# Attention's three interleaved streams in another order, with finer router steps

**Profiler page.** How to read it: one execution, slowest core, us unless ns; L and a number is a source line. 1 busy time by engine, 2 the same in 40 slices (tenths; PEclk the granted TensorE clock), 3 DMA queues, 4 the chain that set the end, 5 groups by cost and what they waited for, 6 DMA issues and landing times. The chain is left out here.

```text
span 5496.6 us, 213818 instructions
## 1 busy us (share of the span) xinstructions
PE 4767.6 (87%) x95610; PEld 3360.1 (61%) x95610; DVE 3415.0 (62%) x8105; ACT 2071.1 (38%) x3542; POOL 1417.0 (26%) x1813
## 2 busy tenths in 40 slices
PE   5898888888888888888988887479999999999990
PEld 2455555555555555555555555368888888888880
DVE  6777766776776776677677766244444444444447
ACT  3444444444444444444444443122223223223223
POOL 0011121112112111211111120254545455555540
PEclk9999998899998899988899998589999999999995
DMA  1000000000000000000100000022222232322226
GB/s 33 19 23 24 27 23 20 23 27 24 20 27 27 20 23 27 23 20 23 30 20 23 27 23 19 29 67 52 43 51 42 51 59 35 59 51 42 35 38 248
DMA packets 175113, 205.96 MB, mean 37 GB/s; under 512 B 49810, under 2 KB 159459, under 8 KB 170083
## 3 DMA queue, kind: packets, MB, share of 16 engines
q0 software_dynamic: 67808, 68.78, 8.1%
q1 hardware_dynamic: 104194, 108.11, 6.3%
q10 hardware_dynamic: 2304, 16.78, 0.8%
HBM read 106.00 MB, written 85.48 MB: 35 GB/s over the span
## 5 line engine op out<-in xcount | busy, mean ns | idle before, releaser
L1766 PE MATMUL bank<-w2s,hidden_T 128*128 128x256 f32 x4096 | 894.5, 379 | 0.0
L1766 PEld LDWEIGHTS bank<-w2s,hidden_T 128*128 128x128 f32 x4096 | 778.2, 190 | 105.8
L1497 POOL DMA_INDIRECT sum_rows<-result_rows,block_token x256 | 403.3, 1575 | 618.9 <-DVE result_rows L1617 532.9
L1612 DVE TENSOR_TENSOR result_rows<-bank,b2s 128x512 f32<-128x512 f32 x128 | 88.4, 691 | 535.9 <-PE bank L1766 535.9
L1104 PE MATMUL bank<-xT_and_z_out,ctrlW 128*128 128x512 f32 x768 | 403.0, 651 | 8.1 <-issue 8.1
L1645 ACT ACTIVATE product_one<-bank 128x512 f32<-128x512 f32 x128 | 76.5, 598 | 875.2 <-PE bank L1715 875.2
L188 POOL TENSOR_TENSOR router_folded<-router_exp 128x16 f32<-128x16 f32 x32 | 11.8, 370 | 1476.5 <-ACT router_exp L284 1476.5
L251 POOL TENSOR_TENSOR router_exp<-router_sorted 128x32 f32<-128x32 f32 x32 | 7.6, 239 | 1492.2 <-DVE router_sorted L236 1492.2
L1104 PE MATMUL bank<-np,p20W 128*128 128x512 f32 x768 | 376.5, 619 | 8.1 <-DVE gate L951 2.9
L1715 PE MATMUL bank<-gathered_sums,w_sums 128*128 128x256 f32 x1536 | 374.7, 380 | 8.4 <-DVE product_u L1583 8.4
L1172 PEld LDWEIGHTS bank<-kqi,bd 32*32 32x32 f32 x16384 | 223.5, 111 | 215.7 <-issue 210.7
(11 more groups left out here) (322 smaller groups left out, 9818.4 us busy)
## 6 DMA issues: line engine op xcount, KB each, us to landing
x<-L_attn_hidden SPq DMA_DIRECT2D x33, 512.0 KB, 4.1
out_squares<-L_attn_hidden SPq DMA_DIRECT2D x32, 512.0 KB, 3.8
x_rows<-x SPq DMA_DIRECT2D x32, 512.0 KB, 3.4
sum_rows<-x SPq DMA_DIRECT2D x32, 512.0 KB, 5.2
sums<-sum_rows SPq DMA_DIRECT2D x16, 1024.0 KB, 6.5
out<-sums ACTq DMA_DIRECT2D x16, 1024.0 KB, 5.0
w1s<-L_ffn_w SPq DMA_DIRECT2D x8, 1024.0 KB, 5.1
w2s<-L_ffn_w SPq DMA_DIRECT2D x8, 1024.0 KB, 7.7
```

Of the source, the lines that this page charges most:

```text
L1497: nc.gpsimd.indirect_dma_start(out=acc[:, :], out_offset=bass.IndirectOffsetOnAxis(ap=icur[:, h, j, i:i + 1], axis=0), in_=ysb[:, j, i, :] ...
L1766: ins = nc.tensor.matmul(banks[2 * t][:, i * D:(i + 1) * D], hT[:, j, m, s0:s0 + P], w2s[:, par, m, :], start=m == 0, stop=m == MT - 1)
```

**Starting point.**

| | before |
|---|---|
| median of 3 runs | 5476.42 us (5464.58 to 5479.82) |
| the profiled execution | 5498.4 us, span 5496.6 us |
| TensorE busy (matmul) | 4767.6 us, 87% |
| VectorE busy | 3415.0 us, 62% |
| ScalarE busy | 2071.1 us, 38% |
| GpSimd busy | 1417.0 us, 26% |
| mean granted TensorE clock | 0.920 |

**Reference program.**

```python
def layer(x):                                             # x: (16, 1024, 256)
    p20 = rmsnorm(complex_scan(x))                        # a rotating, decaying scan along time
    q, k, v, dec, beta, gate = split(x @ ctrl_W + ctrl_b)
    q, k, v = (silu(causal_conv4(t)) for t in (q, k, v))
    q, k, v = (t + ramp * p for t, p in zip((q, k, v), split(p20 @ p20c_W)))
    reads = gated_delta_rule(l2norm(q), l2norm(k), v, log_sigmoid(dec), sigmoid(beta))  # recurrence along time
    out = sigmoid(gate) * (concat(rmsnorm(reads), p20) @ out_W + out_b)
    x = layernorm(x + out)
    scores = softmax(x @ wg)                              # 8 experts
    gvals, gidx = top_k(scores, 2)                        # each expert has a fixed capacity
    return layernorm(x + combine(gelu(dispatch(x, gidx) @ w1 + b1) @ w2 + b2, gvals))
```

**Modification.** The three order strings of TensorE, VectorE and ScalarE are written anew. The router's `pick` on VectorE, one step before, becomes three (`sort`, `search`, `choose`), with the same instructions; its wait for `own_ready` moves from the first to the third. On TensorE the router's logits and its counting products become two steps. On ScalarE the router's exponential becomes a step of its own, ahead of the wait for the logits' bank, and the copies of the logits and of the counts become two. No arithmetic is changed, added or taken away.

Read by steps, TensorE's string before puts the mm1 groups in pairs with a step of A between the pairs, and the first two chunks of the recurrence whole ahead of them. The new string splits these two chunks by the F and G products, and has the mm1 groups as 1, 1, 3, then half a chunk, then 2, 1.

```diff
--- before.py
+++ after.py
@@ -224,19 +224,27 @@
                                            pattern=[[1, P]], channel_multiplier=-1))
         pool.dma_start(self.table[TOPK * N:, :].rearrange("(k p) w -> p k w", p=P), self.spare_rows[:, :, :]).then_inc(self.spare_made, 16)
-    def pick(self, dve, u):
-
-        V, j = self.nc.vector, u % 2
+    def sort(self, dve, u):
+
+        V = self.nc.vector
         dve.wait_ge(self.logits_ready, u + 1)
         if u:
             dve.wait_ge(self.shifted, u)
-        if u > 1:
-            dve.wait_ge(self.own_ready, u - 1)
         for b in range(BPU):
             V.max(self.sorted[:, b, :], self.logits[:, b, :]).then_inc(self.sorted_ready, 1)
+
+    def search(self, dve, u):
+
+        V = self.nc.vector
         dve.wait_ge(self.sorted_ready, (u + 1) * BPU)
         for b in range(BPU):
             V.max_index(self.index[:, b, :], self.sorted[:, b, :], self.logits[:, b, :]).then_inc(self.indexed, 1)
+
+    def choose(self, dve, u):
+
+        V, j = self.nc.vector, u % 2
+        if u > 1:
+            dve.wait_ge(self.own_ready, u - 1)
         dve.wait_ge(self.indexed, (u + 1) * BPU)
         own = self.index[:, :, 0:TOPK].rearrange("p b k -> p k b").unsqueeze(3).broadcast_to([P, TOPK, BPU, E])
         every = self.expert[:, :].unsqueeze(1).unsqueeze(1).broadcast_to([P, TOPK, BPU, E])
@@ -464,9 +472,9 @@
         rc = ring("C", order, banks[6:8])
         ORDERS = dict(
-            pe=("ACCBBCCBBBBABBABBABBACCACCACCACCCCACCACC" "ACCCBBCBBABBAABBABBACBBABABABACABC"),
-            dve=("CBCAAAABBBACBBBBBAACBBACBBBBBCBBACBBBBCB" "BCABCBAACCBBBACAAAAAAAAACAACACABCBABAABB" "AABAAA"),
-            act=("ABBBCBBBBCAAAAAACBBCAAAACBCCACCCCBBBBBAB" "ACBAACAAAACAC"),
+            pe=("ACBBCACBCBBABABBBCBBABCACCACCACCCCACCACC" "ACCBBCBABCBBAABBABABBAABCABCAABCBCB"),
+            dve=("CBCAAAABCBABABBAABBBABCBCBBBBBCBBCBBBBBB" "CBCBCCBACBBCCCAAAAAAAACAAAAAAACAAACCACBA" "BBAAABABB"),
+            act=("ABBBBBBCAACBAABBACAABCABCCAAACCCCCBBBBAB" "AAAABCACACACACC"),
             sp="AACC")
         def program(eng, order, A, B, C):
@@ -768,14 +776,17 @@
                         act.wait_ge(rc.filled, rc.full(u, ("x1T", b)))
                         A(half(x1T, b), rc["x1T", b][:, :], ACT.Copy).then_inc(c_act, 1)
                         yield
+                    if u:
+                        router.exponent(act, u - 1)
+                    yield
                     act.wait_ge(rc.filled, rc.full(u, ("lg",)))
                     act.sem_inc(passed, 1)
                     if u:
-                        router.exponent(act, u - 1)
                         act.wait_ge(router.chosen, 2 * u)
                     A(router.logits[:, :, :], rc["lg",][:, 0:BPU * E].rearrange("p (b e) -> p b e", e=E), ACT.Copy).then_inc(c_act, 1)
                     act.wait_ge(c_act, rc.done(u, ("lg",)))
                     act.sem_inc(router.logits_ready, 1)
+                    yield
                     act.wait_ge(rc.filled, rc.full(u, ("ends",)))
                     if u:
                         router.keep_ends(act, rc["ends",][:, 0:TOPK * BPU * E], u - 1).then_inc(c_act, 1)
@@ -1056,9 +1067,11 @@
                     dve.wait_ge(st_ready.sem, st_ready.of(u))
                     dve.sem_inc(passed, 1)
                     V.tensor_copy(here, flat(S_[0]))
-                    if u:
-                        router.pick(dve, u - 1)
-                    yield
+                    yield
+                    for part in (router.sort, router.search, router.choose):
+                        if u:
+                            part(dve, u - 1)
+                        yield
                     for hh in range(2):
                         dve.wait_ge(ors_ready.sem, ors_ready.of(u, hh + 1))
@@ -1319,7 +1333,9 @@
                 st = Steps(dve, steps, 0)
                 st.start(0)
                 flat = lambda t: t[:, :, :].rearrange("p a b -> p (a b)")
-                router.pick(dve, last)
+                router.sort(dve, last)
+                router.search(dve, last)
+                router.choose(dve, last)
                 V.memset(zero[:, :], 0.0).then_inc(zeroed, 1)
                 V.memset(starts[:, :, :], 0.0)
                 V.tensor_tensor(near[:, :, :], router.pos[:, :, :], router.spare[:, :, :], ALU.subtract)
```

**Outcome.** The kernel now needs 1.1% less time.

| | before | after |
|---|---|---|
| median of 4 runs | 5470.59 us (5464.58 to 5479.82) | 5407.68 us (5402.8 to 5419.35) |
| ratio | | 0.9887, 95% interval 0.9863 to 0.991 |
| the profiled execution, span | 5496.6 us | 5401.0 us |
| TensorE busy | 4767.6 us | 4756.3 us |
| mean granted clock | 0.920 | 0.919 |

The account below looks back on a forecast made before the run. TensorE was taken to bound attention, with only its 12% idle time open to change. A tenth off the issue holes, 0.8 us a unit x 32 = 25 us, and nothing for router steps gave 5451 us, range 5390 to 5515 us.

Parts of the forecast that it names:

- The bound: Attention, about 3,400 us: TensorE, busy 878 to 884 of 1000 us, bounds it; only its 12% idle can change.
- which idle time the change would win: Small products on TensorE: waits for issue, 7.5 us a unit, shrink by a tenth, 0.8 us a unit, 25 us.
- the waits for ScalarE and VectorE: TensorE in attention: 70.6 us over 2800 us, 2.6 us a unit; no gain counted from them.
- A dense product lets the instruction stream catch up: TensorE in attention: small products start at once behind a dense one; even alternation decides the 7.5 us a unit.
- both sides of this: TensorE's order: recurrence, Y and M runs split, but mm1 run longer; with new eviction waits possibly 1 us a unit, 5508 us.
- The finer router steps return nothing: Router steps, off TensorE's path: no gain counted from splitting them.
- Direction and range: Whole kernel: 0.5% faster, 5390 to 5515 us; chances faster 0.53, within 0.3% 0.2, slower 0.27.

**Why the time fell, and where the forecast was right and wrong.**

Two tiles and one word are needed here. oT is the normalised output of the recurrence, which TensorE's output projection reads. bd is a tile of 32x32 blocks: VectorE transposes v out of it, then ScalarE writes the inverse matrix into it, and TensorE loads that as weights of the Y products. An issue hole is idle time of TensorE in which the profile shows nothing awaited.

- **Main cause.** The gain comes from a local move on VectorE and ScalarE, and needs nothing of TensorE's new order. The kernel before let VectorE do a 2.7 us convolution while the norm's factors became ready, then the product into oT, then the last transpose of the inverse and the two transposes of bd (3.1 us). TensorE waited 0.8 us a unit for oT and 1.3 us for ScalarE's copy of the inverse into bd, 55 us in the 2800 us looked at. The new order puts the transposes into the time before the norm's factors arrive and the long convolution behind oT, and ScalarE makes this possible by copying v into bd earlier. With this move made alone, in the orders of before and with TensorE's string untouched, the kernel took 5386.88 us against 5493.14 us, a ratio of 0.9827 (0.9778 to 0.9875); the full change gave 0.9887. With VectorE's half of the move taken out of the changed kernel the ratio became 1.0265, and TensorE waited 3.4 us a unit for bd.
- **The bound was right.** It was said that TensorE bounds attention and that only its 12% of idle time can be won; its idle time went from 12% to 10%, and its busy time stayed (4767.6 and 4756.3 us in the whole kernel).
- **The step that failed: which idle time the change would win.** The forecast took a tenth off the issue holes, 0.8 us a unit or 25 us, for a more even spread of dense and small products on TensorE, and took nothing off the waits for ScalarE and VectorE, which it had counted at 2.6 us a unit. It was the other way round. The holes of all small products were 219.6 us in 2800 us before and 236.0 us after; the waits for bd and oT, 54.8 us, vanished. The full list of waits for other engines fell from 95.2 to 39.7 us, that is from 3.6 to 1.5 us a unit, which times 32 is about 70 us; 63 us were measured.
- **"A dense product lets the instruction stream catch up" fits the trace and did not help.** The holes come every 127 matmuls, where a packet of 16 KB, 256 instructions, has to arrive (a page). The starts of pages are mostly 3.4 us or more apart, while 128 matmuls of 32x32 in a row take about 1.4 us: a page with dense products in it hides more of that time. But the new order made one run of small products longer (mm1 groups in threes and twos) while it split others, and the idle time at page starts was 8.8 us a unit before and 8.7 after. The prediction had named both sides of this and still took a tenth off on balance.
- **The finer router steps return nothing** was right: alone they gave a ratio of 0.9998 (0.9976 to 1.002).
- **Direction and range were right by luck, not for the reason given.** The forecast of 5451 us was 43 us above the 5408 us measured, and its 25 us were to come from holes that did not shrink. The missing term was readable: the timelines of VectorE and ScalarE at the two waits show a convolution ahead of oT and the transposes behind it, and the diff moves just these.
- **What stays open.** What TensorE's new order is worth by itself wasn't measured: with VectorE's and ScalarE's strings of before, or with VectorE's alone, the engines would wait for each other for ever. Its first part alone, with the other strings of before, wasn't timed either. The pair of moves with TensorE's old order came out at 0.9827 and the full change at 0.9887; the intervals touch (0.9778 to 0.9875, 0.9863 to 0.991), so whether TensorE's new order costs something can't be said. Within the pair, ScalarE's earlier copy wasn't timed alone, nor the convolution's move apart from that of the transposes.

**What to carry to other kernels.**

When an engine is bound and still idle, part its idle time by what ends it, and for each wait that names another engine look at that engine's timeline just before: a long instruction of no urgency ahead of the awaited one, or a wait of its own filled with nothing, is what a reordering can win. Orders of engines that execute in order are one matched set. With parts of it put back, the kernel took more than before the change: 2.7% with ScalarE's string back, 4.7% with the second part of TensorE's, 10% with both engines' strings, although the whole set gave a gain of 1%. An interchange is best tried as the smallest set of moves that belong together.

**What the runs showed of the hardware.**

- TensorE's instructions arrive in pages of 256: 694 packets of 16 KB on its instruction queue, and holes at one place modulo 256 of its stream. About nine in ten page starts of attention came 3.4 us or more after the one before (92% before, 88% after; median 4.1 us before, 4.2 after), though 128 matmuls of 32x32 in a row take a median of 1.4 us at the higher clock. That costs 8.7 to 9.7 us of each unit in all orders tried but three, where long waits for engines may have covered some of it (6.4, 6.9 and 7.8 us). At 557 of 565 page starts before, the number of packets landed was the number of pages begun, after dense stretches too: the trace shows no store of pages built up ahead.
- A wait of 3.4 us a unit cost TensorE twice its length. With the wait for bd at 3.4 us the busy time for the same products rose from 93.1 to 96.9 us a unit, and the granted clock was at the lower of its two levels (1.2 instead of 2.4 GHz) for 25.8 us of a unit instead of 16.8 us. With the waits of 0.8 and 1.3 us of the orders of before it was 18.6 us in one profiled execution and 15.2 us in another, no clear difference from 16.8.
